# A second attention that takes the sums without layer norm, with centred weight rows and its wave products in two tiles

### What does this kernel compute?

```python
def _layernorm(x, axis=-1, eps=1e-05):
    m = jnp.mean(x, axis=axis, keepdims=True)
    v = jnp.var(x, axis=axis, keepdims=True)
    return (x - m) / jnp.sqrt(v + eps)

def _L1_attn_ref(x, W_q, W_kv, W_o):
    ...
    q = (x @ W_q.T).reshape(B, S, H, hd)          # H 16 heads of hd 16
    kv = (x @ W_kv.T).reshape(B, S, H, hd)
    qf = _l2_normalize_complex(jnp.fft.fft(q, axis=-1))    # z / its norm over the head
    kvf = _l2_normalize_complex(jnp.fft.fft(kv, axis=-1))
    kvf = jnp.cumsum(kvf, axis=1)
    values_hat = jnp.fft.ifft(qf * kvf, axis=-1).real
    return values_hat.reshape(B, S, D) @ W_o.T

x = x + _L1_attn_ref(_layernorm(x, axis=-1), L1_attn_W_q, L1_attn_W_kv, L1_attn_W_o)
x = x + _L1_xattn_ref(ctx_2048, ctx_2048, _layernorm(x, axis=-1), L1_xattn_ssm_kernel, L1_xattn_D, 8)
```

### Which lines change?

Nine things change together:

- Attention 1 has no layer norm: `add_vector` only adds the sums, `sum_turned` turns `x` itself, and `norm_of` renumbers the waits of the norms that are left.
- `centre` takes the mean out of every row of W_q and W_kv: VectorE, in attention 0, in its unit M - 3 of M = 8.
- The wave tables are 128x128, for eight heads. A fold of q or kv is two matmuls of 128 columns (before: two of 256), one of the output weights a single matmul of 256 (before: two).
- The complex product goes to two tiles, `straight` and `crossed`, without the two additions; TensorE adds them as it turns them (eight accumulating transposes in place of four).
- ScalarE squares and copies both tiles before it takes the first root, and splits ring weights after the roots, no longer before the squares.
- Two more head tables get their diagonal term in attention 0 (eight), two fewer in experts 0.
- Heads move: of the ones made between experts 0 and attention 1 (four) one stays; convolution 0 makes three (before: one), attention 1 makes five more between its steps (before: four).
- Convolution 1 sums its products with accumulating transposes in place of matmuls by the identity.
- The two tables that were 256x256 in DRAM are loaded as 128x128.

```diff
@@ norms
+def norm_of(phase):
+    return phase if phase < 3 else phase - 1
+    def add_vector(self, dve, tile_sum, ready):
+        for b in range(B):
+            ready(b)
+            dve.tensor_tensor(self.x[:, b, :], self.x[:, b, :], tile_sum(b), ALU.add).then_inc(self.x_added, 1)
+    def sum_turned(self, pe, k, b, banks):
+        pe.wait_ge(self.x_added, (k - 1) * B + b + 1)
+        for c in range(DC):
+            last = pe.transpose(banks(c), self.x[:, b, c * P:(c + 1) * P], self.ident[:, :])
+        return last
@@ Ahead
+    def centre(self, dve):
+        dve.wait_ge(self.raw_loaded, 16 * self.RAW_LOADS)
+        self.core.settle(dve, dve.tensor_reduce(self.row_sum[:, :, :], self.raw[:, 0:2, :, :], AX.X, ALU.add))
+        self.core.settle(dve, dve.tensor_scalar(self.row_mean[:, :, :], self.row_sum[:, :, :], 1.0 / D, None, ALU.mult))
+        for i in range(2):
+            for c in range(DC):
+                row = self.raw[:, i, c, :]
+                dve.tensor_scalar(row, row, self.row_mean[:, i, c:c + 1], None, ALU.subtract).then_inc(self.centred, 1)
     def fold(self, pe, steps, banks):
...
-            for c in range(DC):
-                last = pe.matmul(self.core.bank[banks[f % 2]][:, 0:D], self.raw[:, left, c, m * P:(m + 1) * P],
-                                 self.raw[:, right, c, :], start=c == 0, stop=c == DC - 1)
+            if i < 2:
+                for c in range(DC):
+                    pe.wait_ge(self.centred, i * DC + c + 1)
+                    last = pe.matmul(out[:, c * P:(c + 1) * P], self.raw[:, i, c, m * P:(m + 1) * P], self.waves[:, 0, :],
+                                     start=c == 0, stop=c == DC - 1, skip_group_check=True)
+            else:
+                last = pe.matmul(out[:, 0:D], self.waves[:, 1, :], self.raw[:, i, m, :], start=True, stop=True)
@@ attention0, vector, for m in range(M)
             if m == M - 2:
                 ahead.add_skip(dve, SKIPS_AT[m])
+            if m == M - 3:
+                ahead.centre(dve)
             recip(m)
@@ experts, vector, end of layer 0
-            core.norm_vector(dve, phase + 1, lambda b: ps_y(s_end, b), tile_ready)
+            core.add_vector(dve, lambda b: ps_y(s_end, b), tile_ready)
@@ attention1, tensor
         for b in range(B):
-            core.norm_turned(pe, phase, b, lambda c: ps_n[b][:, c * P:(c + 1) * P]).then_inc(xt_done, 1)
+            core.sum_turned(pe, phase, b, lambda c: ps_n[b][:, c * P:(c + 1) * P]).then_inc(xt_done, 1)
+            fill(b)
...
         def turn(b):
             pe.wait_ge(pp_done, b + 1)
+            pe.wait_ge(crossed_clear, 1)
             for c in range(DC):
-                last = pe.transpose(ps_p[b][:, c * P:(c + 1) * P], pp[:, b, c * P:(c + 1) * P], ident[:, :])
+                out = ps_p[b][:, c * P:(c + 1) * P]
+                pe.matmul(out, straight[:, b, c, :], ident[:, :], start=c == 0, stop=False, is_transpose=True,
+                          skip_group_check=True)
+                last = pe.matmul(out, crossed[:, b, c, :], ident[:, :], start=False, stop=c == DC - 1, is_transpose=True,
+                                 skip_group_check=True)
@@ attention1, scalar
-        ring.split_hi(act, Layer0.slots + 1)
         for b in range(B):
             act.wait_ge(qk_done, b + 1)
             act.activation(sq[:, b, :], ps_qk[b][:, :], ACT.Square).then_inc(sq_done, 1)
             act.activation(qk[:, b, 0:D], ps_qk[b][:, 0:D], ACT.Copy).then_inc(q_copied, 1)
-            act.wait_ge(norm2_done, b + 1)
-            act.activation(root[:, b, :], norm2[:, b, :], ACT.Sqrt).then_inc(root_done, 1)
-        for i in range(B + 1):
-            fill(i)
+        take_root(0)
+        fill(B, 0)
+        take_root(1)
+        fill(B, 1)
+        ring.split_hi(act, Layer0.slots + 1)
+        for b in range(B):
+            fill(B + 1 + b)
@@ attention1, vector, multiply
-            dve.tensor_tensor(pp[:, b, both], q[:, both], c[:, both], ALU.mult)
-            dve.tensor_tensor(ii[:, b, :], q[:, IC], c[:, IC], ALU.mult)
-            dve.tensor_tensor(pp[:, b, IC], q[:, RC], c[:, IC], ALU.mult)
-            dve.tensor_tensor(ir[:, b, :], q[:, IC], c[:, RC], ALU.mult).then_inc(prod_done, 1)
-            dve.wait_ge(prod_done, b + 1)
-            dve.tensor_tensor(pp[:, b, RC], pp[:, b, RC], ii[:, b, :], ALU.subtract)
-            dve.tensor_tensor(pp[:, b, IC], pp[:, b, IC], ir[:, b, :], ALU.add).then_inc(pp_done, 1)
+            dve.tensor_tensor(straight[:, b, :, upper], q[:, :, upper], c[:, :, upper], ALU.mult)
+            dve.tensor_tensor(straight[:, b, :, IC], q[:, :, RC], c[:, :, IC], ALU.mult)
+            dve.scalar_tensor_tensor(out=crossed[:, b, :, RC], in0=q[:, :, IC], scalar=-1.0, in1=c[:, :, IC], op0=ALU.mult,
+                                     op1=ALU.mult)
+            dve.tensor_tensor(crossed[:, b, :, IC], q[:, :, IC], c[:, :, RC], ALU.mult).then_inc(pp_done, 1)
@@ convolution1, tensor
-                    last = pe.matmul(ps_o[b][:, c * P:(c + 1) * P], z[:, c * B + b, i, :], ident[:, :], start=i == 0,
-                                     stop=i == CW - 1)
+                    last = pe.matmul(ps_o[b][:, c * P:(c + 1) * P], z[:, c * B + b, i, :], ident[:, :],
+                                     start=c == 0 and i == 0, stop=c == DC - 1 and i == CW - 1, is_transpose=True,
+                                     skip_group_check=True)
@@ places
-EARLY_SKIPS = 6
-SKIPS_AT = {4: (0, 1), 5: (2, 3), 6: (4, 5)}
+EARLY_SKIPS = 8
+SKIPS_AT = {4: (0, 1), 5: (2, 3, 4), 6: (5, 6, 7)}
 END_ATTENTION0 = Place((0, 1), folds=range(0, 2))
-AT_CONV0 = Place((4, 5), folds=range(2, 3))
-IN_CONV0 = (Place((4, 5), folds=range(3, 4)), Place((4, 5), folds=range(4, 5)),
-            Place((4, 5), folds=range(5, 6), heads=range(0, 1)))
-AT_EXPERTS0 = Place((4, 5), heads=range(1, 5))
-IN_EXPERTS0 = (Place((4, 5)), Place((4, 5), heads=range(5, 6)), Place((4, 5)), Place((4, 5)))
-AT_ATTENTION1 = Place((4, 5), heads=range(6, 10))
-IN_ATTENTION1 = (Place((7, 5), heads=range(10, 12)), Place((7, 5), heads=range(12, 13)), Place((7, 5), heads=range(13, 14)))
+AT_CONV0 = Place((4, 5), folds=range(2, 4))
+IN_CONV0 = (Place((4, 5), folds=range(4, 5)), Place((4, 5), folds=range(5, 6), heads=range(0, 2)),
+            Place((4, 5), heads=range(2, 3)))
+AT_EXPERTS0 = Place((4, 5), heads=range(3, 7))
+IN_EXPERTS0 = (Place((4, 5)), Place((4, 5), heads=range(7, 8)), Place((4, 5)), Place((4, 5)))
+IN_ATTENTION1 = (Place((4, 5), heads=range(8, 9)), Place((7, 5)), Place((7, 5), heads=range(9, 11)),
+                 Place((7, 5), heads=range(11, 12)), Place((7, 5), heads=range(12, 14)))
```

More of the change, by code:

```diff
@@ L45 @@
 H1, HF = 16, 16
-RC = slice(2 * H1, 9 * H1)
-IC = slice(9 * H1, 16 * H1)
+H8 = H1 // DC
+RC = slice(2 * H8, 9 * H8)
+IC = slice(9 * H8, 16 * H8)
+def norm_of(phase):
+    return phase if phase < 3 else phase - 1
 class Stage:
@@ L201, in apply @@
         def apply(b):
-            dve.wait_ge(self.rstd_done, k * B + b + 1)
+            dve.wait_ge(self.rstd_done, norm_of(k) * B + b + 1)
             dve.tensor_scalar(self.xn[:, b, :], self.x[:, b, :], self.mv[:, b, 0:1], self.rstd[:, b:b + 1],
@@ L222, in norm_vector @@
                 step(b)
+    def add_vector(self, dve, tile_sum, ready):
+        for b in range(B):
+            ready(b)
+            dve.tensor_tensor(self.x[:, b, :], self.x[:, b, :], tile_sum(b), ALU.add).then_inc(self.x_added, 1)
     def norm_gpsimd(self, pool, k):
         for b in range(B):
-            pool.wait_ge(self.var_done, k * B + b + 1)
+            pool.wait_ge(self.var_done, norm_of(k) * B + b + 1)
             pool.tensor_tensor(self.rstd[:, b:b + 1], self.vare[:, b:b + 1], self.minus_half[:, 0:1],
                                ALU.pow).then_inc(self.rstd_done, 1)
+    def sum_turned(self, pe, k, b, banks):
[3 more added lines that the diff above has]
+        return last
     def norm_turned(self, pe, k, b, banks):
-        pe.wait_ge(self.xn_done, k * B + b + 1)
+        pe.wait_ge(self.xn_done, norm_of(k) * B + b + 1)
         for c in range(DC):
@@ L372 @@
 class Ahead:
-    FOLDS = ((0, 2), (1, 2), (3, 4))
+    FOLDS = 3 * DC
     def __init__(self, core, ctx):
         self.core = core
-        self.raw = core.sbuf(ctx, "fold_raw", [P, 5, DC, D])
+        self.raw = core.sbuf(ctx, "fold_raw", [P, 3, DC, D])
+        self.waves = core.sbuf(ctx, "waves", [P, 2, P])
+        self.row_sum = core.sbuf(ctx, "row_sum", [P, 2, DC])
+        self.row_mean = core.sbuf(ctx, "row_mean", [P, 2, DC])
         self.w = core.sbuf(ctx, "fold_w", [P, DC, 3 * D])
@@ L386, in __init__ @@
         self.y = core.sbuf(ctx, "ahead_y", [P, CB, S, CW])
-        (self.raw_loaded, self.taps_loaded, self.skip_added, self.pairs_made, self.done, self.kept) = core.sems(
-            "ahead_", "raw_loaded taps_loaded skip_added pairs_made done kept")
+        (self.raw_loaded, self.taps_loaded, self.centred, self.skip_added, self.pairs_made, self.done, self.kept) = core.sems(
```

(90 more changed lines are left out.)

### What did one profiled run look like?

One profiled execution on the slowest core, in us unless ns is written; L12 is line 12 of the kernel. 1 busy time (PEld: TensorE's weight loads), 2 busy tenths in 40 slices (PEclk: granted clock), 3 DMA queues, 4 the chain that ended last, 5 costly groups with the idle time before them and its releaser, 6 DMA issues.

```text
span 233.6 us, 4505 instructions; the slowest of 8 cores (225.8 to 233.6 us)
## 1 busy us (share of the span) xinstructions
PE 209.2 (90%) x1527; PEld 193.0 (83%) x1527; DVE 167.6 (72%) x369; ACT 127.2 (54%) x302; POOL 147.5 (63%) x160
## 2 busy tenths in 40 slices
PE   2598999999898995969999999998958899999994
PEld 2577889999786894969999999997546799999994
DVE  2477876898748694493999998996396736568854
ACT  2343877665872039536677667755731406667631
POOL 2257699677595986864887887773063407657841
PEclk9999999999999999997999999999997999999999
DMA  5993794922924560052334644653003000443001
GB/s 102 247 293 100 197 360 141 328 71 62 351 97 134 198 267 0 4 179 90 135 137 151 233 158 144 212 187 137 3 0 135 3 0 3 135 140 129 3 3 46
DMA packets 16326, 31.03 MB, mean 133 GB/s; under 512 B 2352, under 2 KB 9392, under 8 KB 15920
## 3 DMA queue, kind: packets, MB, share of 16 engines
q1 hardware_dynamic: 16304, 30.74, 40.6%
HBM read 30.48 MB, written 0.26 MB: 132 GB/s over the span
## 4 chain that ended last, share of the span: by engine, by line
PE 69%; DVE 11%; ACT 7%; DMA 7%; issue 3%; SPq 2%; POOL 0%; DVEq 0%; ACTq 0%
PE bank L108 17%; PE bank L110 15%; PE bank L109 15%; DMA pick_raw<-in_pick 4%; PE bank L1617 3%; PE bank L603 3%; DMA a_w_raw<-in_L_attn_Wq 3%; PE bank L611 2%; PE bank L1494 1%; PE bank L593 1%; PE bank L167 1%; ACT in_h L120 1%; DVE a_qk L903 1%; PE bank L600 1%; ACT picked L120 1%
## 5 line engine op out<-in xcount | busy, mean ns | idle before, releaser
L124 POOL TENSOR_TENSOR f_h_l<-f_h,f_h_h 128x256 fp32r<-128x256 f32 x39 | 32.2, 826 | 26.4 <-ACT f_h_h L120 26.4
L110 PE MATMUL bank<-f_xT_h,in_l 128*128 128x256 f32 (+1 forms) x164 | 46.7, 285 | 0.0
L108 PE MATMUL bank<-f_xT_h,in_h 128*128 128x256 f32 (+1 forms) x164 | 46.7, 285 | 0.0
L109 PE MATMUL bank<-f_xT_l,in_h 128*128 128x256 f32 (+1 forms) x164 | 46.5, 283 | 0.0
L124 POOL TENSOR_TENSOR in_l<-in_raw,in_h 128x512 fp32r<-128x512 f32 x26 | 34.7, 1335 | 1.8 <-DVE xn L203 1.6
L108 PEld LDWEIGHTS bank<-f_xT_h,in_h 128*128 128x128 f32 (+1 forms) x164 | 31.5, 192 | 0.0
L110 PEld LDWEIGHTS bank<-f_xT_h,in_l 128*128 128x128 f32 (+1 forms) x164 | 31.4, 192 | 0.0
L109 PEld LDWEIGHTS bank<-f_xT_l,in_h 128*128 128x128 f32 (+1 forms) x164 | 31.4, 191 | 0.0
L120 ACT ACTIVATE in_h<-in_raw 128x1024 fp32r<-128x1024 f32 x21 | 22.2, 1057 | 12.6 <-PE bank L110 12.6
L108 PE MATMUL bank<-out_h,f_h_h 128*128 128x256 f32 (+1 forms) x82 | 23.6, 288 | 1.5 <-issue 1.0
L120 ACT ACTIVATE f_h_h<-f_h 128x256 fp32r<-128x256 f32 (+1 forms) x41 | 17.0, 415 | 13.2 <-DVE f_h L1378 9.5
(11 more groups left out here) (203 smaller groups left out, 611.6 us busy)
## 6 DMA issues: line engine op xcount, KB each, us to landing
in_raw<-in_L_in SPq DMA_DIRECT2D x21, 512.0 KB, 3.9
out_raw<-in_L_out SPq DMA_DIRECT2D x21, 256.0 KB, 4.2
taps_sb<-in_taps SPq DMA_DIRECT2D x2, 2048.0 KB, 11.5
a_w_raw<-in_L_attn_Wq SPq DMA_DIRECT2D x4, 512.0 KB, 6.3
a_wo_raw<-in_L_attn_Wo SPq DMA_DIRECT2D x4, 512.0 KB, 6.4
pick_raw<-in_pick SPq DMA_DIRECT2D x1, 1664.0 KB, 10.0
a_w_raw<-in_L_attn_Wk SPq DMA_DIRECT2D x4, 128.0 KB, 5.5
a_w_raw<-in_L_attn_Wv SPq DMA_DIRECT2D x4, 128.0 KB, 6.3
```

The costliest lines, as they stand in the source:

```text
L108: pe.matmul(out, lh, rh, start=start, stop=False, **more)
L109: pe.matmul(out, lh, rl, start=False, stop=False, **more)
L110: return pe.matmul(out, ll, rh, start=False, stop=stop, **more)
L124: return eng.tensor_tensor(dst, src, hi.bitcast(F32), ALU.subtract)
```

### How fast was the old version?

| | |
|---|---|
| timed runs (3), slowest core | median 235.87 us, 234.86 to 237.71 |
| profiled execution, span of its slowest core (6) | 233.6 us |
| spans of the eight cores | 225.8 to 233.6 us |
| mean granted TensorE clock, cores 6 and 4 | 0.985 and 1.000 |
| PE, DVE, ACT, POOL busy | 90%, 72%, 54%, 63% |
| chain that ended last | PE 69%, DVE 11%, ACT 7%, DMA 7% |
| attention 1, from the first sum of `x` to the last | 161.2 to 180.8 us |

### What happened to the run time?

Run time went down by 1.3%.

| | before | after |
|---|---|---|
| timed runs, slowest core | median 236.38 us | median 233.61 us |
| profiled execution, its own time | not given beside the page | 233.19 us |
| span of its slowest core | 233.6 us (core 6) | 230.9 us (core 7) |
| spans of the eight cores | 225.8 to 233.6 us | 225.8 to 230.9 us |

The ratio is 0.9871 with a 95% interval of 0.9830 to 0.9913: faster by 1.3%, or 3.0 us. Both medians are of five runs; for before these are two more than ahead of the prediction. One run of the changed kernel, at 249.06 us with clocks of 0.81 to 0.87 on the four cores of one die, is in its median but not in the ratio, which is why the medians lie only 2.8 us apart.

A forecast was written before the change was run, and what follows sets the result against it. The prediction took attention 1 as bound by its chain and attention 0 by VectorE without gaps, all else as unchanged. From 235.9 us, 3.0 off and 1.7 on gave 234.6 us, 8 in 10 between 231.0 and 238.0.

The forecast's parts named there:

- convolution 1 taken as unchanged: Convolution 1: no change in time, since the transposes cost what the matmuls did.
- Attention 1: forecast 3.0 us shorter: Attention 1: bound by its chain, not by a busy engine; the stage becomes 3.0 us shorter.
- the products without two additions: Attention 1: two additions go, the last of which took 1.34 us; first tile's products ready about 3 us sooner.
- The projection: Attention 1: with the turn needing only the sum of x and one head, the projection starts 1.85 us sooner.
- through the first root: Attention 1: the root queues behind the second tile's squares and copy on ScalarE; about 0.8 us reaches the products.
- the 1.66 us for which TensorE waited before the turn: Attention 1: this TensorE wait of 1.66 us goes.
- the heads before the turn and the doubled transposes: Attention 1: these take back 0.5 to 1 us of the gain.
- Attention 0: forecast 1.7 us longer: Attention 0: VectorE has only 0.92 us free where centring comes; the stage becomes 1.7 us longer.
- centring: Attention 0, VectorE: reduction 1.3, small step 0.2, four passes 1.5; 3.0 us in all, 2.1 beyond the gap.
- The two head tables more in attention 0: Attention 0: two more skips add some 0.5 us.
- the halved folds: Attention 0: the first two folds, halved, give back 0.86 us.
- The strongest rival: Attention 0: VectorE stretches beside GpSimd, centring takes 5 us or more, time 238 us; slower by over 1% had 0.24.

### Why the time came out as it did, and where the prediction failed

**The main cause.** The kernel is 1.3% faster (236.38 to 233.61 us, ratio 0.9871, interval 0.9830 to 0.9913) because convolution 1 now sums its 32 product tiles with accumulating fp32 transposes in place of fp32 matmuls by the identity. A matmul of 128 columns is two records that start 0.11 us apart, a transpose is one: 7.41 us for 64 records became 3.85 us for 32. TensorE has nothing else to do there and the sums, the norm and all of experts 1 stand behind it, so all of it is on the chain of waits that ends the kernel. This part alone, in the kernel before, gave 233.44 us (ratio 0.9884), and the changed kernel without it 237.39 us (1.0065). The stretch from convolution 1's first product to the last weighed slot moved by 3.59 and 3.55 us, and it did so on every one of the eight cores.

**The step that failed: convolution 1 taken as unchanged, "the transposes cost what the matmuls did".** The prediction had 0 us there and the runs showed 3.6. The profile of before already showed the difference. A turn of two 128x128 tiles is two records there, while the twelve matmuls of the folds are 24; and by shape the sums stood at 64 records for 32 tiles:

```profile
L425 PE MATMUL bank<-fold_raw 128*128 128x256 f32 x24 | 6.0, 379 | 0.0
L1617 PE MATMUL bank<-ident_sb,c_z 128*128 128x128 f32 x64 | 7.4, 277 | 0.0
```

The mean of one record (277 ns, and 276 for a transpose) hides it, since the records overlap: back to back they start 0.11 us apart. What counts is records times that distance. The Trainium skill, in "Perfetto Trace Analysis", section Transposes, says to do a logical transpose as a transpose and not as a standard matmul, since transposes have logic that skips the arithmetic. The trace agrees with the advice: 3.85 us against 7.41 us for the same tiles. The Trainium skill also says, in "TensorE: Matmul & The Clock Gate", section PE-mode transpose, that TensorE in transpose mode does not count as busy in the same way for the clock. By that rule the clock might have fallen behind the sums. Here it did not: the stretches before, with and behind the sums of the changed kernel all show 1.00, but with ordinary matmuls on both sides, so this is no test of the rule.

```profile
180.00:184.20 4.20, 3.28 (x25) 2.71 (x23) 3.39 (x11) 2.51 (x5) 2.02 (x3) 1.00 0.13 49
184.20:188.20 4.00, 3.98 (x35) 3.76 (x35) 3.44 (x8) 0.00 (x0) 1.45 (x2) 1.00 0.01 4
188.20:192.00 3.80, 3.60 (x29) 3.02 (x28) 2.46 (x9) 1.11 (x3) 1.89 (x3) 1.00 0.00 0
```

(In these rows come the stretch, its length, the busy times of PE, PEld, DVE, ACT and POOL, the granted clock, the DMA share and GB/s.)

**Attention 1: forecast 3.0 us shorter, measured 1.7.** The mechanism was right as far as the products. The turn without a norm and with one head before it, and the products without two additions (3.1 us for the first tile before, 0.8 after), had the first tile's products ready 3.75 us sooner after the first sum of `x` (10.85 us in place of 14.60; forecast 3). The projection started 2.2 us sooner (forecast 1.85), and 1.55 us of that came through the first root, where the forecast had 0.8. Of the 3.75 us, 2.3 us were left at the end of the stage on a core whose clock stays up (18.22 to 15.91). The forecast's own sum does not close: the 1.66 us for which TensorE waited before the turn were a wait for these very products, so they are in the 3 us already, and 3 less "0.5 to 1" gives 2.0 to 2.5 us and not 3.0. Two more things were off. The two heads that now stand between the second running sum and the turn of the products hold it for 1.2 us at full clock: with them moved behind the attention, the turn started 0.06 us after its products and the stage took 15.5 us on average. The prediction counted "the heads before the turn and the doubled transposes" as 0.5 to 1 us together; they took 1.4, 1.1 for the heads and 0.3 for the transposes. And the clock took more. The wait before the turn is gone, but the one ahead of the first running sum grew from 1.35 to 2.21 us; these are the two rows, first before and then after:

```profile
171.43 0.67 PE L1485 MATMUL bank<-a_qk,before_sb 128*128 128x256 f32 x2 [1.35 <-DVE a_qk L1555]
171.80 0.67 PE L1532 MATMUL bank<-a_qk,before_sb 128*128 128x256 f32 x2 [2.21 <-DVE a_qk L1618]
```

From 0.2 us before the end of that wait to 1.6 us after it, the clock of five of the eight cores fell to half for 3.4 us, which makes of 15.9 us some 17.2 to 17.6. Before, three cores fell, all of them behind the wait before the turn, which cost them 0.9 to 1.2 us. By the mean of the cores the clock takes 0.6 us more than before, and 2.3 less 0.6 is the 1.7 measured. That the longer wait brings the falls is read from their order in time; three cores had the same wait and no fall, and no run tests it. Part of the wait is the first root, which now starts 0.8 us behind its sum of squares, as forecast (before: 0.04).

**Attention 0: forecast 1.7 us longer, measured 1.5 on most cores and 2.8 on some.** VectorE had 0.92 us free in the unit where the weight rows are centred, and centring took 2.5 us (forecast 3.0: the four subtractions took 1.14 in all and not 1.5). With centring left out the stretch is within 0.1 us of before, so centring is nearly the whole cost. The two head tables more in attention 0 delay the next row maximum by 0.47 us (forecast 0.5), and 0.39 of it is made up behind that, where the halved folds stand (forecast 0.86). What the forecast lacked is the clock. Centring delays the last unit's rotation by 1.5 us, TensorE runs dry around it, and on two of eight cores (in other executions three or four) the clock then fell to half. It did so on none of 24 cores without centring. The windows of the changed kernel on such a core show PE busy for 1.22 and 0.83 us of two times 2, and then a clock of 0.65 and 0.50:

```profile
56.00:58.00 2.00, 1.22 (x12) 0.98 (x10) 2.00 (x4) 0.95 (x2) 1.34 (x2) 1.00 0.83 169
58.00:60.00 2.00, 0.83 (x6) 0.59 (x6) 2.00 (x5) 0.77 (x2) 0.73 (x2) 1.00 0.91 212
60.00:62.00 2.00, 2.00 (x10) 1.95 (x11) 1.71 (x7) 1.70 (x9) 0.03 (x1) 0.65 0.95 313
62.00:64.00 2.00, 2.00 (x8) 1.71 (x8) 1.38 (x3) 1.34 (x8) 2.00 (x4) 0.50 0.91 336
```

In the kernel before (core 6) only one such window is short of work, and the clock stays:

```profile
58.00:60.00 2.00, 1.15 (x10) 0.86 (x9) 1.95 (x5) 2.00 (x8) 0.00 (x0) 1.00 1.00 177
60.00:62.00 2.00, 2.00 (x17) 1.87 (x16) 1.31 (x3) 1.38 (x8) 0.99 (x1) 1.00 1.00 403
```

The dry stretch alone does not decide it. On core 0 of the changed kernel TensorE was as idle, and its clock stayed up:

```profile
54.00:56.00 2.00, 0.91 (x9) 0.68 (x8) 2.00 (x4) 0.60 (x1) 1.75 (x2) 1.00 1.03 422
56.00:58.00 2.00, 1.15 (x8) 0.86 (x9) 2.00 (x4) 1.10 (x4) 0.28 (x1) 1.00 0.98 418
58.00:60.00 2.00, 2.00 (x16) 1.86 (x16) 1.81 (x7) 1.38 (x10) 0.48 (x1) 1.00 0.65 194
```

**The sum.** The forecast was 235.9 - 3.0 + 1.7 = 234.6 us, and 233.6 us was measured, inside the range of 231.0 to 238.0. It came near by luck, through two errors that offset each other: the two stages it weighed net to about -1.3 in the forecast and to nothing or a small loss in the runs (1.0065 with the sums put back), and the 3.6 us that decided stood in the stage it set aside. The forecast of the change itself, 1.3 us, is less than half of the 3.0 measured; the kernel before timed 0.5 us above the 235.9 that the sum starts from. The rest of the change adds up by stages as well: 1.5 to 2.8 us lost in attention 0, 1.7 gained in attention 1 and 0.4 lost in experts 1 make a loss of 0.2 to 1.5 us, and 0.7 to 2.4 were measured with the sums put back. The strongest rival, a centring of 5 us or more beside GpSimd, did not come: GpSimd was at work for the first 1.3 us of the centring on all eight cores, and yet the reduction took 1.21 us and each subtraction 0.35 on every core.

**Left open.** Experts 1 takes 0.39 us more in the changed kernel than with the sums changed alone; no run tests the reason. The product of the two ratios 0.9884 and 1.0065 would put the whole change at 0.995, and it was timed at 0.987; the three were not all timed side by side. By the mean over cores and runs the whole change and the sums changed alone come out level, at 228.3 us each (without the run at 249.06), against 231.3 before and 232.3 with the sums put back.

### What carries over to other kernels?

Where fp32 tiles are added on TensorE through the identity, look at the records per tile and use the accumulating transpose; here it halved the pass, and as TensorE was on the chain there, all of it was gained. Before a stage is taken as unchanged, put the records of each rewritten line side by side: an edit of a few arguments of one call was worth more than the rest of the change. Work moved into a gap costs about what it is longer than the gap (2.5 us into 0.92 cost 1.45), plus the clock if it lets TensorE run dry. And work put in as filling is best placed where TensorE waits: between a result and its next step it held attention 1 for 1.2 us, though moving it behind the stage did not make this kernel faster.

### What did the runs show of the hardware that was not expected?

- An fp32 transpose of 128x128 is one record, 0.11 us apart back to back, and eight of them accumulate in one place of PSUM here; the fp32 matmul of the same tile by the identity is two records and takes 0.22 us.
- After the same wait of TensorE (2.21 us ahead of the first running sum on cores 4 and 7 of the changed kernel) the granted clock fell from 1.0 to 0.5 (2.4 to 1.2 GHz) on one core for 3.4 us and stayed up on the other, with the same instructions. In attention 0 such a fall cost 1.3 us and in attention 1 from 1.3 to 1.7.
- The end of attention 0 differs by 4 to 7 us between cores of one execution and by 1.6 us on average between two executions of the same code, while the stretch from its sixth row maximum to its last sum repeats to 0.05 us on cores whose clock stays up. Only stretches of the second kind show what an edit did.
